# Part of a selective scan's output product moved from GpSimd to TensorE and ScalarE, and an add from VectorE to GpSimd

**Trace summary.** One profiled execution on the slowest core, in us unless ns is written; L12 is line 12 of the kernel. 1 busy time (PEld: TensorE's weight loads), 2 busy tenths in 40 slices (PEclk: granted clock), 3 DMA queues, 4 the chain that ended last, 5 costly groups with the idle time before them and its releaser, 6 DMA issues. The chain is left out here.

```text
span 27883.3 us, 601976 instructions
## 1 busy us (share of the span) xinstructions
PE 26555.1 (95%) x242880; PEld 20096.8 (72%) x242880; DVE 25752.1 (92%) x24430; ACT 19516.8 (70%) x38384; POOL 23394.5 (84%) x10688
## 2 busy tenths in 40 slices
PE   9999999998999999999899999999989999999998
PEld 6776775775677677578567767767856776775785
DVE  8998998997899899899789989989978998998997
ACT  6776775775677677577567767757756776775775
POOL 7996995994799699599479969959947996995994
PEclk9999999999999999999999999999999999999999
DMA  3332333331333233333133323333313332332331
GB/s 108 106 102 83 108 106 85 108 111 45 104 108 102 83 107 106 85 108 111 45 106 106 102 85 106 107 85 108 109 48 105 105 105 84 105 108 85 109 110 47
DMA packets 3555690, 2679.60 MB, mean 96 GB/s; under 512 B 3255540, under 2 KB 3258828, under 8 KB 3294776
## 3 DMA queue, kind: packets, MB, share of 16 engines
q1 hardware_dynamic: 481016, 2618.60, 26.2%
q10 hardware_dynamic: 3071872, 22.20, 6.4%
HBM read 2541.99 MB, written 111.15 MB: 95 GB/s over the span
## 5 line engine op out<-in xcount | busy, mean ns | idle before, releaser
L1068 POOL TENSOR_TENSOR regB<-regB,regA 128x1024 f32<-128x1024 f32 x9216 | 21495.9, 2378 | 521.9 <-ACT carry L928 502.3
L1031 DVE TENSOR_TENSOR_SCAN regB<-regB,carry,ps 128x512 f32<-128x512 f32 x16128 | 19034.6, 1256 | 76.4 <-PE ps L816 69.5
L939 ACT ACTIVATE regB<-regB,a_neg 128x512 f32<-128x512 f32 x18432 | 12176.8, 709 | 1.2 <-issue 0.3
L816 PE MATMUL ps<-regA,regB 64*128 64x128 f32 x147456 | 10744.2, 285 | 106.2 <-DVE regB L1031 62.1
L816 PEld LDWEIGHTS ps<-regA,regB 64*128 64x128 f32 x147456 | 9006.6, 188 | 2397.8 <-issue 2139.7
L830 PE MATMUL ps<-ident,regB 128*128 128x128 f32 x73728 | 10074.4, 280 | 352.7 <-POOL regB L1068 216.2
L830 PEld LDWEIGHTS ps<-ident,regB 128*128 128x128 f32 x73728 | 7943.4, 141 | 2218.7 <-issue 776.0
L928 ACT ACTIVATE carry<-regB 128x2 f32<-128x2 f32 x9216 | 1886.1, 205 | 5517.1 <-DVE regB L1031 4959.5
L1031 DVE TENSOR_TENSOR_SCAN regB<-regB,ps 128x512 f32<-128x512 f32 x2304 | 2603.0, 1198 | 378.1 <-PE ps L816 318.0
L1058 POOL TENSOR_TENSOR regB<-regB,u 128x512 f32<-128x512 f32 x1140 | 1616.8, 1418 | 0.0
L396 POOL TENSOR_TENSOR regB<-regB,u 128x512 f32<-128x512 f32 x12 | 15.2, 1265 | 1684.2 <-DVE regB L450 1684.2
(11 more groups left out here) (115 smaller groups left out, 14527.9 us busy)
## 6 DMA issues: line engine op xcount, KB each, us to landing
regA<-c SPq DMA_DIRECT2D x1536, 1024.0 KB, 4.7
regA<-eye SPq DMA_DIRECT2D x384, 2048.0 KB, 7.6
regA<-x_in SPq DMA_DIRECT2D x16, 1536.0 KB, 11.6
x_keep<-regA SPq DMA_DIRECT2D x16, 1536.0 KB, 12.4
regA<-x_keep SPq DMA_DIRECT2D x16, 1536.0 KB, 10.9
regB<-xd SPq DMA_DIRECT2D x128, 192.0 KB
xd<-regB SPq DMA_DIRECT2D x64, 192.0 KB
x_out<-regA SPq DMA_DIRECT2D x8, 1536.0 KB
```

The lines of the kernel that those rows point to most:

```text
L816: mm = nc.tensor.matmul(b.rearrange("p (t s) -> p s t", s=2), dtuT[at, up, q, :], diag[at, cp, q, g], start=True, stop=True)
L939: nc.scalar.activation(decays[:, g % 2, s], dt[:, up, :], ACT.Exp, scale=a_neg[:, c[0], d, 2 * g + s:2 * g + s + 1]).then_inc(a_made, 1)
L1031: nc.vector.tensor_tensor_scan(ring[:, g % RING, s, way], decays[:, g % 2, s, way], b[:, s, way], 0.0 if begun else carry[:, d, at:at + 1] ...
L1068: nc.gpsimd.tensor_tensor(ring[:, g % RING], ring[:, g % RING], c_all[:, g], ALU.mult).then_inc(g_made, 1)
```

**Timings so far.**

| | before |
|---|---|
| time, median of 3 runs | 27871.05 us (27863.17 to 27879.37) |
| the profiled execution's own span | 27883.3 us |
| TensorE busy (weight loads) | 26555.1 us, 95% (20096.8 us, 72%) |
| VectorE busy | 25752.1 us, 92% |
| ScalarE busy | 19516.8 us, 70% |
| GpSimd busy | 23394.5 us, 84% |
| DMA engines, mean | 96 GB/s |

**Computes.**

```python
dts = jnp.einsum('bkrl,kdr->bkdl', dts, dt_w)
A = -jnp.exp(A_logs.astype(jnp.float32)).reshape(K, D_INNER, D_STATE)
dt = jax.nn.softplus(dts + dt_bias[None, :, :, None])
...
def step(h, inp):
    ut, dtt, bt, ct = inp
    dA = jnp.exp(dtt[..., None] * A)
    h = dA * h + (dtt * ut)[..., None] * bt[:, :, None, :]
    y = jnp.einsum('bkdn,bkn->bkd', h, ct)
    return (h, y)
```

**Modification.** Of a unit's eight pairs of states, pair 5 goes another way. GpSimd no longer multiplies it by C. TensorE turns the raw states of its two halves, one after the other, into the bank that also takes the turned `dt*u`; there time lies on the partitions, so ScalarE multiplies by C with a scale for each partition (four copies of 128 x 128 for each half) into `hT`; TensorE turns `hT` back onto the unit's output, together with the sum of the other pairs. C of that pair comes once a chunk by a DMA of its own. The last add of softplus moves from VectorE, where it read PSUM, to GpSimd, where it reads SBUF; VectorE's step before it now writes SBUF. The scratch for softplus shrinks by one tile and its space goes to `hT`; the weights for z give up part of their place.

```diff
-POOL_DTU = 3
+POOL_DT, POOL_DTU = 3, 4
+TURNED = 5
+ACT_H0, ACT_H1 = 7, 0
...
+            def weighed(c, d, g):
+                return unit(c, d) * (PAIRS - 1) + g + (g < TURNED)
...
+                    def load_cT(c, cp):
+                        k, n, _, _ = c
+                        rows = c_dram[l][k, place(k, n), 2 * TURNED * T:2 * (TURNED + 1) * T]
+                        sp.dma_start(cT[:, cp], rows.rearrange("(s q p) -> p s q", s=2, p=P),
+                                     allow_slow_non_contiguous=True).then_inc(cT_loaded, 16)
...
-                        wait(pe, dt_made, unit(c, d))
+                        wait(pe, sp_half, unit(c, d))
...
                     def turn_dtu(c, d):
                         pe.wait_ge(dtu_made, unit(c, d) + 1)
+                        wait(pe, h_kept, 2 * (unit(c, d) - 1))
...
+                        if g == TURNED:
+                            turn_h(c, d, 1, yT_mm)
+                            return
+                        pe.wait_ge(g_made, weighed(c, d, g))
...
+                    def turn_h(c, d, s, turned):
+                        pe.wait_ge(scanned, 2 * half(c, d, TURNED) + 2)
+                        wait(pe, dtT_made, min(unit(c, d) + 2, (LAST[3] + 1) * NDB))
+                        wait(pe, h_kept, 2 * unit(c, d) + s)
+                        for q in range(QS):
+                            at = slice(q * P, (q + 1) * P)
+                            mm = nc.tensor.matmul(ps[:, T_BANK, at], ring[:, TURNED % RING, s, at], ident[:],
+                                                  start=q == 0, stop=q == QS - 1, is_transpose=True)
+                        mm.then_inc(turned, 1)
...
                     def turn_y(c, d, up):
-                        for q in range(QS):
-                            at = slice(q * P, (q + 1) * P)
-                            mm = nc.tensor.matmul(ps[:, Y_BANK + up, at], yT[:, at], ident[:],
-                                                  start=False, stop=q == QS - 1, is_transpose=True)
+                        pe.wait_ge(h_kept, 2 * unit(c, d) + 2)
+                        for turned in (*hT, yT):
+                            for q in range(QS):
+                                at = slice(q * P, (q + 1) * P)
+                                mm = nc.tensor.matmul(ps[:, Y_BANK + up, at], turned[:, at], ident[:],
+                                                      start=False, stop=turned is yT and q == QS - 1,
+                                                      is_transpose=True)
...
+                                if g == TURNED + 2:
+                                    turn_h(this, d, 0, h_mm)
...
+                    def weigh_turned(c, d, s, cp):
+                        U = unit(c, d)
+                        if s == 0:
+                            act.wait_ge(h_mm, U + 1)
+                        else:
+                            act.wait_ge(yT_mm, half(c, d, TURNED) + 1)
+                        if d == 0:
+                            act.wait_ge(cT_loaded, (c[3] + 1) * 16)
+                        if U == 0:
+                            act.wait_ge(odd_stored, odd_all(l))
+                        wait(act, y_mm, U)
+                        for q in range(QS):
+                            at = slice(q * P, (q + 1) * P)
+                            kept = nc.scalar.activation(hT[s][:, at], ps[:, T_BANK, at], ACT.Copy,
+                                                        scale=cT[:, cp, s, q:q + 1])
+                        kept.then_inc(h_kept, 1)
...
+                                if g == ACT_H0:
+                                    weigh_turned(this, d, 0, par)
+                                if g == ACT_H1 and (old := behind(this, before, d, 0, PAIRS)):
+                                    weigh_turned(old[0], old[1], 1, (par + (old[0] is not this)) % 2)
...
-                    def make_dt(c, d, up):
+                    def bound_log(c, d):
                         U = unit(c, d)
                         dve.wait_ge(sp_ln, U + 1)
-                        nc.vector.scalar_tensor_tensor(ps[:, Z_BANK, :], sp_t[:, 2], LN_SLACK, ps[:, Z_BANK, :],
+                        nc.vector.scalar_tensor_tensor(sp_t[:, 1], sp_t[:, 1], LN_SLACK, ps[:, Z_BANK, :],
                                                        ALU.add, ALU.min).then_inc(sp_half, 1)
-                        dve.wait_ge(sp_half, U + 1)
-                        wait(dve, a_made, 2 * PAIRS * (U - 1))
-                        nc.vector.tensor_tensor(dt[:, up, :], ps[:, Z_BANK, :], sp_t[:, 0],
-                                                ALU.add).then_inc(dt_made, 1)
...
+                        if g == (TURNED + RING) % PAIRS:
+                            wait(dve, carried, J - RING + 1)
...
-                                    make_dt(*nxt, par_of(nxt[0], par, this, nxt[1]))
+                                    bound_log(*nxt)
...
+                    def make_dt(c, d, up):
+                        U = unit(c, d)
+                        pool.wait_ge(sp_half, U + 1)
+                        wait(pool, a_made, 2 * PAIRS * (U - 1))
+                        nc.gpsimd.tensor_tensor(dt[:, up, :], sp_t[:, 1], sp_t[:, 0], ALU.add).then_inc(dt_made, 1)
...
                     def weigh(c, d, g):
                         S = c[3]
+                        if g == TURNED:
+                            return
                         if d == 0:
                             pool.wait_ge(c_loaded[g // 2], (S + 1) * 16)
...
+                                if nxt and g == POOL_DT:
+                                    make_dt(*nxt, par_of(nxt[0], par, this, nxt[1]))
```

More of the change, by code:

```diff
@@ L62 @@
 V_ALL = V_TAP + NDB * TAPS
-B_SCAN = (2 * RING + 4 + 2 + 1 + 2 + 1 + 3 + 1) * T
+B_SCAN = (2 * RING + 4 + 2 + 1 + 2 + 1 + 2 + 1 + 1) * T
 B_STATS = NCB * NCH * 6
@@ L116, in build @@
         dts = regB[:, o:o + T]; o += T
-        sp_t = regB[:, o:o + 3 * T].rearrange("p (s t) -> p s t", s=3); o += 3 * T
+        sp_t = regB[:, o:o + 2 * T].rearrange("p (s t) -> p s t", s=2); o += 2 * T
         yT = regB[:, o:o + T]; o += T
+        hT = (regB[:, o:o + T], xd_odd[:, T:2 * T]); o += T
         decays = regB[:, o:o + 4 * T].rearrange("p (q s t) -> p q s t", q=2, s=2); o += 4 * T
@@ L122, in build @@
         carry = sb("carry", [P, NDB, NS])
-        z_w = xd_odd[0:CB, T:4 * T].rearrange("p (c e) -> p c e", c=NCB)
+        cT = sb("cT", [P, 2, 2, QS])
+        z_w = xd_odd[0:CB, 2 * T:2 * T + NCB * DI].rearrange("p (c e) -> p c e", c=NCB)
         o = 0
@@ L446, in first_dt @@
                         dve.wait_ge(in_mm, NCH)
-                        nc.vector.scalar_tensor_tensor(ps[:, FIRST_Z, :], sp_t[:, 2], LN_SLACK, ps[:, FIRST_Z, :],
+                        nc.vector.scalar_tensor_tensor(ps[:, FIRST_Z, :], sp_t[:, 1], LN_SLACK, ps[:, FIRST_Z, :],
                                                        ALU.add, ALU.min).then_inc(sp_half, 1)
@@ L534, in first_softplus @@
                         act.wait_ge(sp_exp, 1)
-                        nc.scalar.activation(sp_t[:, 2], ps[:, FIRST_Z, :], ACT.Ln, bias=1.0).then_inc(sp_ln, 1)
+                        nc.scalar.activation(sp_t[:, 1], ps[:, FIRST_Z, :], ACT.Ln, bias=1.0).then_inc(sp_ln, 1)
                     nc.scalar.preload_act_table_set("natural_log_exp_and_others")
@@ L680, in scan @@
              z_mm, sp_abs, sp_exp, sp_ln, sp_half, dt_made, dtu_made, tr_mm, dtT_made, diag_loaded,
-             a_made, b_made, scanned, carried, g_made, yT_mm, yT_kept, y_mm, y_kept, dw_loaded, col_made) = sems[:27]
+             a_made, b_made, scanned, carried, g_made, yT_mm, yT_kept, y_mm, y_kept, dw_loaded, col_made,
+             h_mm, h_kept, cT_loaded) = sems[:30]
             c_loaded = (c_q0, c_q1, c_q2, c_q3)
@@ L753, in _ @@
                         load_c(chunk_of(0, 0, 0), h)
+                    load_cT(chunk_of(0, 0, 0), 0)
                     wait_even(sp)
@@ L769, in step @@
                             for h in range(PAIRS // 2):
-                                sp.wait_ge(g_made, half(this, NDB - 1, 2 * h + 1) + 1)
+                                sp.wait_ge(g_made, weighed(this, NDB - 1, 2 * h + (2 * h + 1 != TURNED)))
                                 load_c(after, h)
+                            wait(sp, h_kept, 2 * NDB * S)
+                            load_cT(after, 1 - par)
                         else:
@@ L776, in step @@
                             sp.dma_start(xT[:, 0], x_half_of(l, b, 0)).then_inc(x_half0, 16)
-                            sp.dma_start(z_w, w_in[l]).then_inc(zw_loaded, 16)
+                            sp.dma_start(z_w, w_in[l][:, :, DI:]).then_inc(zw_loaded, 16)
                     chunks(sp, step)
@@ L825, in sums @@
                             wait(pe, y_kept, U - 1)
-                        pe.wait_ge(g_made, J + 1)
+                        if g == TURNED:
+                            turn_h(c, d, 1, yT_mm)
+                            return
```

(6 more changed lines are left out.)

**Estimate beforehand.** The prediction took full TensorE to bound the scan: 0.94 + 0.17 - 0.32 us plus a possible wait, taken as 0.98 us a unit, times 1,152 about 1,130 us more, giving 29,000 us (28,550 to 29,450).

**Effect.** The kernel now needs 18.2% more time.

The changed kernel takes 32948.35 us (median of 4 runs) where the kernel before takes 27868.14 us on the same chip (4 runs, one more than in the table above): a ratio of 1.1818, 95% interval 1.1802 to 1.1834. That is 5,080 us more, or 4.41 us for each of the 1,152 units; 29,000 us had been forecast.

What follows compares the result with a forecast made beforehand.

Steps and rivals of the forecast that it cites:

- the sum itself: On TensorE, per unit: 0.94 us turns back plus 0.17 us gap minus 0.32 us slack, at least 0.8 us.
- a term for a wait of TensorE: On TensorE, the first turn's wait until ScalarE has emptied the shared bank, which may add 0.1 to 0.4 us.
- the room for eight scalings: On ScalarE, busy 374 of 500 us: it can take eight small scalings, by estimate about 2 us.
- the 0.98 us of the forecast: On TensorE, time added to each of 1,152 scan units, about 1,130 us in all.
- The other side: TensorE's gaps close as slack; a unit falls by VectorE's 0.69 us to 19.4 us, 27,100 us; faster: 0.06.

**Why the prediction was wrong.**

The forecast was 29,000 us (28,550 to 29,450), slower by about 1,130 us, on the ground that TensorE is full and gets eight more 128 x 128 turns in each unit (a chunk of 512 steps times a block of 128 channels; there are 1,152). The kernel became slower, but by 5,080 us.

- **The main cause.** The change lets GpSimd make `dt*u` for the next unit after the product of pair 4 (of 0 to 7) instead of ahead of it, and puts a new add of 1.27 us in front of both. TensorE's in-order list turns `dt*u` ahead of the inputs of pair 7 and of the raw states, so it stood still for 2.6 us in each unit, and with it VectorE, ScalarE and again GpSimd. With `dt*u` put back to its early place and all else of the change kept, the kernel took 29,279 us, 4.9% over the kernel before and not 18.2%; with the late `dt*u` alone in the kernel before, it took 30,846 us, 10.5% more, though no work was added there.
- **The step that failed** is the sum itself. It added up each engine's work in a unit (VectorE 19.4 us, GpSimd 18.7, TensorE 0.98 us more than before) and concluded that what the others gain stays behind TensorE. It had a term for a wait of TensorE, 0.1 to 0.4 us until ScalarE has emptied the PSUM bank that the new turns share with the turn of `dt*u`, but looked for it at the new turns. It never asked when `dt*u` itself would come, although the change moves it in GpSimd's list; a sum of busy times does not see the order of a list. The same holds for ScalarE, of which it said that it has the room for eight scalings of about 2 us: they took 2.3 us (two groups of 1.14) and it had the room, but they stand ahead of its carries, the copies of each pair's last state that GpSimd's products wait for.
- **What stood in its place** is a loop over the unit: `dt*u`, its turn, the inputs of pair 7 and the turn of the raw states, ScalarE's scalings and carries, six products of GpSimd with the add among them, and `dt*u` again. From one turn of `dt*u` to the next it takes 24.62 us on average, where the kernel before took 20.21 us. Shortening a link shortened the time by about as much: the add of 1.27 us taken off GpSimd's list gave back 1.17 us a unit; ScalarE's carries put ahead of its scalings, which let GpSimd start the product of pair 7 1.00 us sooner in the round that was read, gave back 1.15 us. TensorE's clock is part of it: in 787 of 1,140 rounds the sixteen weight loads behind the wait were slow, most of them at 1.78 us or more and not 0.97 us, and those rounds average 25.17 us, the others 23.39 us. No run held the clock and the wait apart.
- **What held.** The direction, but mostly for another reason: of the 4.41 us lost in a unit only 1.19 us were left with `dt*u` early. TensorE was full (491.96 of 500 us), and those 1.19 us (1,372 us in all) come near the 0.98 us of the forecast. A unit scanned along the image's rows, without a wait, took 20.76 us there (0.72 us more than the 20.04 us of the kernel before), one along its columns 21.53 us, of which 0.80 us is the same wait for `dt*u`. How much of the 1.19 us is the added turns alone was not isolated: the run meant for that, the turned pair with `dt*u` early and the add on VectorE, took 29,394 us and had VectorE full (495.55 of 500 us).
- **The other side**, that VectorE's gain of 0.69 us would show and the kernel take 27,100 us, was rightly held unlikely. Here the add paid on GpSimd only where GpSimd's list had room: with `dt*u` early, moving it off VectorE gave 115 us (29,394 to 29,279 us), and there VectorE's add was a slow one, 1745 ns; with `dt*u` late, moving it cost 1,344 us (a loss of 5,080 us, and of 3,736 us with the add on VectorE).

**What to carry to other kernels.**

Where several engines are full and each works an in-order list, add up not only each engine's work but also each loop through the lists: from an operand's maker to its user, to what stands behind that user, and back to the maker; a loop that is longer than the fullest engine's work sets the time. When a change moves one instruction in one list, find who uses its result and what stands behind that use. If all engines become less busy at once, look for such a loop, and start at the wait of the engine that was full.

**What the hardware showed.**

An add of two 128 x 512 float32 tiles on VectorE took 692 ns with one operand in PSUM and 1745 ns with both in SBUF, with GpSimd at work on SBUF beside it. The Trainium skill says in "SBUF — State Buffer", section "Summary: rules for kernel authors", that of a VectorE instruction with two SBUF inputs and a GpSimd instruction that reads SBUF the second to issue waits until the first is done; the 1,053 ns added agree with that, being less than one GpSimd product of 2.37 us. The least, the median and the longest time of that add, over the whole run with the add back on VectorE and `dt*u` early, and then over the kernel before:

```profile
L1082 DVE TENSOR_TENSOR regB<-regB x1140: 691/1826/2674, 151.4 to 28932.8; 128x512 f32<-128x512 f32 x190
...
L1012 DVE TENSOR_TENSOR regB<-ps,regB x1140: 690/692/693, 152.4 to 27428.3; 128x512 f32<-128x512 f32 x190
```

Two operands in SBUF were not slow by themselves: the four adds of 1,140 that began while GpSimd was idle took 691 to 693 ns. Each of the other 1,136 began during one of GpSimd's products and ended 0.55 us after that product did. So the move of VectorE's operand from PSUM to SBUF cost more than the 0.69 us that its whole add had taken before.

TensorE's granted clock fell to 0.93 over a stretch in which it waited once a unit for 2.6 us, and was 1.00 in the same stretch with `dt*u` early. In the changed kernel the next sixteen weight loads of the inputs were slow behind 787 of 1,140 such waits, 1.79 us at the most, where they took 0.97 us with the clock up; with `dt*u` early they were slow in 33 of 1,140 units. So a wait on a full TensorE can cost more than its length.
